# Second layer: one convolution tap behind each spread, convolutions shifted by half a step

## The diff under test

LAG goes from 3 to 2, and a block of the convolution is cut in two: the residual and taps 0 to 3 in the second half of step b + 2, taps 4 to 8 in the first half of step b + 3. Most spreads are followed by one tap. The wait for the activation of the next four rows moves from tap 0 to tap 3. `filters` goes to the end of the odd steps, `turn_filters` behind spread 2, `turn_split` behind spread 5. The last block goes to two PSUM banks that the half-size last step leaves free, so that its residual needs no wait. ScalarE and VectorE get matching orders.

```diff
-LAG = 3
+LAG = 2
...
+        last_conv_ps = psum[:, 1:4:2, :]
...
+        def conv_bank(b):
+            return conv_ps if b + 1 < NB else last_conv_ps
...
             def residual(b):
-                if b:
+                if b < 0:
+                    return
+                if b and b + 1 < NB:
                     pe.wait_ge(out_done, b)
...
             def conv_tap(b, t):
                 if t == 0:
-                    residual(b)
+                    pe.wait_ge(y_done, b + 1)
+                if t == 3:
                     pe.wait_ge(y_done, b + 2)
                     if b + 1 == NB:
                         pe.wait_ge(y_edge, 1)
...
             turn_split(0)
+            filters(1)
             pe.wait_ge(sel_cf_done, 1)
             for i in range(NS):
-                b, f = i - LAG, i // 2 + 1
-                opens = i % 2 == 0 and f < NF
-                if opens:
-                    filters(f)
+                before, b, f = i - LAG - 1, i - LAG, i // 2 + 1
+                even = i % 2 == 0
                 spread_filter(i, 0)
+                conv_taps(before, 4)
                 spread_filter(i, 1)
-                conv_taps(b, 0, 1)
+                conv_taps(before, 5)
                 spread_filter(i, 2)
+                conv_taps(before, 6)
+                if even and f < NF:
+                    turn_filters(f)
                 spread_filter(i, 3)
-                conv_taps(b, 2, 3)
+                conv_taps(before, 7)
                 spread_filter(i, 4)
+                conv_taps(before, 8)
                 spread_filter(i, 5)
-                conv_taps(b, 4, 5)
-                if opens:
-                    turn_filters(f)
-                spread_filter(i, 6)
-                conv_taps(b, 6)
-                spread_filter(i, 7)
-                conv_taps(b, 7)
-                spread_filter(i, 8)
                 if i + 1 < NS:
                     turn_split(i + 1)
-                conv_taps(b, 8)
-            for b in range(NS - LAG, NB):
-                for t in range(TAPS):
-                    conv_tap(b, t)
+                spread_filter(i, 6)
+                residual(b)
+                conv_taps(b, 0)
+                spread_filter(i, 7)
+                conv_taps(b, 1, 2)
+                spread_filter(i, 8)
+                conv_taps(b, 3)
+                if not even and f + 1 < NF:
+                    filters(f + 1)
+            conv_taps(NB - 2, 4, 5, 6, 7, 8)
+            residual(NB - 1)
+            conv_taps(NB - 1, 0, 1, 2, 3, 4, 5, 6, 7, 8)
...
                 if more and even:
                     filt_keep(f)
+                    filt_square(f)
                 if more and not even:
                     filt_split(f)
                     filt_split_mid(f)
-                if i:
-                    leaky(i - 1)
-                if more and even:
-                    filt_square(f)
-                if i < len(NORM["act"]):
-                    normalise(i)
+                if i > LAG:
+                    final(i - LAG - 1)
                 if more and even:
                     filt_sqrt(f)
                     filt_epsilon(f)
                 if i + 1 < NS:
                     stack_keep(i + 1)
-                if i >= LAG:
-                    final(i - LAG)
+                if i:
+                    leaky(i - 1)
+                if i < len(NORM["act"]):
+                    normalise(i)
             leaky(NS - 1)
-            for b in range(NS - LAG, NB):
+            for b in range(NB - 2, NB):
                 final(b)
...
                 tap(i, 0)
                 tap(i, 1)
-                tap(i, 2)
                 if more and not even:
                     split_residue(f)
+                tap(i, 2)
                 tap(i, 3)
                 if more and not even:
                     split_last(f)
                 tap(i, 4)
+                if more and even:
+                    square_sum(f)
                 tap(i, 5)
                 add(i, 5)
                 tap(i, 6)
+                if more and even:
+                    filter_reciprocal(f)
                 tap(i, 7)
                 if more and even:
-                    square_sum(f)
+                    filter_normalise(f)
                 tap(i, 8)
-                if more and even:
-                    filter_reciprocal(f)
-                if more and even:
-                    filter_normalise(f)
```

More of the change, by code:

```diff
@@ L527, in residual @@
                         r0 = SR * b + 2 + 2 * h
-                        mm = pe.matmul(conv_ps[C * h:C * h + C, s, :], ident32_sb[C * s:C * s + C, C * s:C * s + C],
+                        mm = pe.matmul(conv_bank(b)[C * h:C * h + C, s, :], ident32_sb[C * s:C * s + C, C * s:C * s + C],
                                        E[C * s:C * s + C, r0:r0 + 2, 1:1 + W], start=True, stop=False)
@@ L542, in conv_tap @@
                         r0 = SR * b + 2 * h + dy
-                        mm = pe.matmul(conv_ps[C * h:C * h + C, s, :], wconv_sb[C * s:C * s + C, t, :],
+                        mm = pe.matmul(conv_bank(b)[C * h:C * h + C, s, :], wconv_sb[C * s:C * s + C, t, :],
                                        Y[C * s:C * s + C, r0:r0 + 2, dx:dx + W],
@@ L792, in final @@
                     act.wait_ge(stored[b % OSLOTS], 32 * (b // OSLOTS))
-                act.activation(stage[:, b % OSLOTS], conv_ps, ACT.Identity, bias=bconv_c).then_inc(out_done, 1)
+                act.activation(stage[:, b % OSLOTS], conv_bank(b), ACT.Identity, bias=bconv_c).then_inc(out_done, 1)
             act.dma_start(mlpc[:, :], mlp).then_inc(mlp_in, 16)
```

## The program it belongs to

```python
def layer1(x):
    sf = einsum('bchw,kc->bkhw', x, Ws) + bs        # 9 spatial filter values a pixel
    sf = (sf - mean_k(sf)) / (std_k(sf) + 1e-10) * STD_SPATIAL
    h = relu(x.mean(axis=(2, 3)) @ W1.T + b1)
    cf = h @ W2.T + b2                              # 9 filter values a channel, normalised too
    out = 0
    for t in range(9):
        u, v = t // 3, t % 3
        out = out + xp[:, :, u:u + H, v:v + W] * cf[:, :, t] * sf[:, t:t + 1]
    out = where(out >= 0, out, 0.1 * out)
    out = conv3x3(out, Wc) + bc                     # 64 -> 64 channels, zero padding
    return x + out
```

## The kernel as it stood

| | before |
|---|---|
| time, median of 3 runs | 857.33 us (855.52 to 884.44) |
| time of the profiled execution | 855.47 us |
| its span, slowest core | 853.7 us (cores: 847.8 to 853.7) |
| TensorE matmul busy | 709.3 us, 83% |
| VectorE busy | 646.7 us, 76% |
| GpSimd busy | 649.1 us, 76% |
| ScalarE busy | 492.6 us, 58% |
| L1031 `tap`, VectorE | 264 full-size products, 1201 ns each |
| L543 `conv_tap`, TensorE | 2304 matmul records, 594 ns each |

### Profiler output for the unedited kernel

One profiled execution on the slowest core, in us unless ns is written; L12 is line 12 of the kernel. 1 busy time (PEld: TensorE's weight loads), 2 busy tenths in 40 slices (PEclk: granted clock), 3 DMA queues, 4 the chain that ended last, 5 costly groups with the idle time before them and its releaser, 6 DMA issues.

```text
span 853.7 us, 19739 instructions; the slowest of 8 cores (847.8 to 853.7 us)
## 1 busy us (share of the span) xinstructions
PE 709.3 (83%) x7951; PEld 367.9 (43%) x7951; DVE 646.7 (76%) x758; ACT 492.6 (58%) x1051; POOL 649.1 (76%) x453
## 2 busy tenths in 40 slices
PE   5788888888888877356988998899889988898886
PEld 2576676676667666112233332333233333333332
DVE  0667676767776775698798989888888888888950
ACT  2899999999999996324243434343534353324221
POOL 2277787888888786268789888988898889888880
PEclk9699998999999998555999999999999999999999
DMA  8633333344432120056568676867686768676762
GB/s 220 198 102 102 101 115 101 105 122 133 124 104 63 53 65 15 12 99 120 114 137 168 136 156 136 170 136 155 137 169 137 155 137 167 138 156 137 159 138 55
DMA packets 32724, 105.56 MB, mean 124 GB/s; under 512 B 4355, under 2 KB 4858, under 8 KB 30714
## 3 DMA queue, kind: packets, MB, share of 16 engines
q0 software_dynamic: 14256, 51.12, 31.9%
q1 hardware_dynamic: 18090, 52.97, 22.2%
q10 hardware_dynamic: 288, 0.21, 0.1%
HBM read 36.13 MB, written 16.78 MB: 62 GB/s over the span
## 4 chain that ended last, share of the span: by engine, by line
PE 31%; DVE 27%; ACT 20%; issue 13%; POOL 6%; DMA 2%; SPq 0%; DVEq 0%; ACTq 0%; POOLq 0%
DVE work L1031 12%; PE bank L543 12%; ACT work L690 6%; ACT work L664 5%; PE bank L446 4%; DVE bank L1031 4%; PE bank L528 4%; POOL work L1192 3%; PE bank L515 3%; DVE work L1039 3%; ACT work L793 2%; PE bank L479 2%; PE bank L378 2%; ACT work L671 2%; DMA image<-in_x 2%
## 5 line engine op out<-in xcount | busy, mean ns | idle before, releaser
L1031 DVE TENSOR_TENSOR work<-bank,image 128x1024 f32<-128x1024 f32 (+1 forms) x264 | 307.3, 1201 | 59.6 <-PE bank L515 59.5
L1242 POOL TENSOR_TENSOR work<-work 128x1024 f32<-128x1024 f32 (+1 forms) x99 | 248.2, 2507 | 61.6 <-DVE work L1039 58.3
L543 PE MATMUL bank<-image,l1c 64*64 64x512 f32 x2304 | 282.3, 594 | 0.0
L446 PE MATMUL bank<-work 128*64 128x128 f32 (+1 forms) x2304 | 152.7, 282 | 19.5 <-ACT work L690 19.5
L515 PE MATMUL bank<-work,sel_sf 54*64 54x512 bf16 x1170 | 112.6, 406 | 54.7 <-DVE work L1031 25.5
L446 PEld LDWEIGHTS bank<-work 128*64 128x64 f32 x2304 | 129.8, 147 | 53.1 <-ACT work L690 34.7
L690 ACT ACTIVATE work<-work 128x1024 f32<-128x1024 f32 x128 | 134.4, 1050 | 14.1 <-DVE work L910 7.1
L1192 POOL TENSOR_TENSOR work<-l0c,work 128x1024 f32<-128x1024 f32 x45 | 106.5, 2367 | 28.1 <-ACT work L684 22.2
L543 PEld LDWEIGHTS bank<-image,l1c 64*64 64x64 f32 x2304 | 83.2, 133 | 99.7 <-issue 84.5
L910 DVE TENSOR_TENSOR work<-l0c,bank 128x1024 f32<-128x1024 f32 x83 | 99.1, 1210 | 28.7 <-PE bank L446 27.5
L515 PEld LDWEIGHTS bank<-work,sel_sf 54*64 54x64 bf16 x1170 | 32.2, 107 | 187.1 <-DVE work L1031 93.3
(11 more groups left out here) (116 smaller groups left out, 847.4 us busy)
## 6 DMA issues: line engine op xcount, KB each, us to landing
work<-work POOLq DMA_DIRECT2D x96, 512.0 KB, 4.8
out<-work SPq DMA_DIRECT2D x64, 256.0 KB, 4.1
image<-in_x SPq DMA_DIRECT2D x15, 1024.0 KB, 7.7
work<-in_xt SPq DMA_DIRECT2D x51, 256.0 KB, 3.5
work<-in_xt SPq DMA_DIRECT2D x17, 288.0 KB, 4.5
image<-in_x SPq DMA_DIRECT2D x4, 256.0 KB, 6.2
work<-work POOLq DMA_DIRECT2D x3, 256.0 KB, 3.6
l1c<-in_l_const SPq DMA_DIRECT2D x1, 571.5 KB
```

What stands on the lines that cost most here:

```text
L446: mm = pe.matmul(low_ps[m % 2][C * s:C * s + C, out_lo:out_hi], xt_sb[:, NG * q + j, s, :], moving[s][:, lo:hi], start=(j == 0), stop=(j = ...
L543: mm = pe.matmul(conv_ps[C * h:C * h + C, s, :], wconv_sb[C * s:C * s + C, t, :], Y[C * s:C * s + C, r0:r0 + 2, dx:dx + W], start=False, s ...
L1031: dve.tensor_tensor(dst.rearrange("p (r w) -> p r w", w=W), spread.rearrange("p (r w) -> p r w", w=W), E[:, r0:r0 + rows_of(i), dx:dx + W] ...
L1242: pool.tensor_tensor(a, a, prod[DMA_PAIRS[k][0]][:, 0:n], ALU.add).then_inc(pool_done, 1)
```

## Expected

VectorE was taken to set the second layer's pace. Steps of 13.3 instead of 14.2 us save some 27 us over 31 steps, the pipeline's end about 6: sum 33 us, from 857.3 to 824 us, range 811 to 840.

## Timing with the edit

The edit cost 2.1% of the run time.

| | before | after |
|---|---|---|
| time, median of 4 runs | 856.42 us | 874.12 us |
| ratio, 95% interval | | 1.021 (1.018 to 1.024) |
| time of the profiled execution | 855.47 us | 873.19 us |
| its span, slowest core | 853.7 us | 871.4 us |
| from the first chain addition to the last, 32 steps | 453.5 us | 476.3 us |

That it is slower is clear; whether by more than 2% is not, as the interval begins at 1.018. The changed kernel was timed in this set alone.

The account below looks back on a forecast made before the run.

Parts of the forecast that it names:

- POOL ... allows near 12.7 us and should not bind first: GpSimd as next limit in the second layer: its wait for VectorE's addition leaves steps near 12.7 us, so VectorE binds first.
- the slack: GpSimd's wait for VectorE's addition in the profiled stretch before the change: 49.1 us, taken as about 1.6 us a step.
- Step time: Second-layer steps: one tap behind most spreads lets VectorE's products run unbroken, about 13.3 instead of 14.2 us, some 27 us over 31 steps.
- Spread and tap every 1.08 us: TensorE's pace in the half-size last step, less than one product of 1.16 us, so products should run unbroken.
- 0.3 to 0.5 left over: Loss left per step, in us, for two taps between spreads 7 and 8, the residual with tap 0, and filter matmuls.
- The end of the pipeline: After the loop: four taps and one residual move into it, two residual waits of about 1.23 us go; about 6 us.
- The strongest other side: TensorE meets new in-order waits at step borders, 1.5 us each, giving 865 us; any slower outcome had chance 0.04.

## Review

### Why the prediction was wrong

It said 824 us, faster by 33 us; the change made the kernel slower by 17.7 us (856.4 to 874.1, ratio 1.021).

The main cause of the measured outcome is the output store's new moment. In a step GpSimd issues three accumulating transfers, and its additions wait for them; it keeps its order, so additions and transfers form a ring. The change ends each convolution block in mid-step, so the store that follows the block starts about 6 us later against these transfers and runs between the first and the second. The second then lands 7.2 us after its issue instead of 4.9 (medians from 440 to 800 us), GpSimd waits for it, and VectorE waits for the additions that free its product buffers. With one line that holds the store back until the second transfer has landed, and all else of the change kept, the kernel took 826.0 us instead of 874.1. Without the stores of 30 of the 32 blocks it took 823.0 us (one execution).

- **GpSimd ("POOL ... allows near 12.7 us and should not bind first").** This is the step that failed. The prediction took all of GpSimd's waiting for VectorE's addition off the step of 14.2 us, and put the accumulating transfers and the stores at nothing. With VectorE faster, GpSimd did bind: it waited 80.3 us for transfers from 440 to 835 us, VectorE waited 51.1 us for GpSimd, and a step took 14.9 us. Two things were wrong in it. The smaller one is the slack: the 49.1 us in a stretch of 395 us, or 28 steps, are 1.8 us a step and not 1.6, and they were not all free. By the landing records of the kernel before, about 30 of the 47.5 us from 440 to 800 us came after the first transfer had landed, 1.2 us a step, which by this estimate leaves 13.0 us; the second transfer was used 0.1 to 0.6 us after its landing in every second step, where 0.1 means that GpSimd took it as soon as it landed, and 1.1 to 2.0 us after it in the others. The larger one is the store. Without stores GpSimd waited for transfers 26.4 us in 360 us, but VectorE for GpSimd only 7.6 us, and a step took 13.3 us; with the stores at their new moment the same waits were 74.5 and 45.6 us. The prediction did not ask when the stores start, although the change moves the copy that releases them.
- **Step time (13.3 instead of 14.2 us by one tap behind each spread).** The mechanism was right: VectorE's wait for spreads fell from 46.8 to 17.7 us from 440 to 835 us. Spread and tap every 1.08 us, which the prediction had from a half-size step, holds in full-size steps too (636.40 to 637.48 us with the store behind the second transfer). The size was right where the store does not interfere: with the store so placed the chain additions run from 372.8 to 802.9 us, 13.4 us a step. But in part by luck: the terms given, 11.6 us of products and addition, about 1 of filter work and 0.3 to 0.5 left over, make 12.9 to 13.1 us and not 13.3. In that run VectorE still waited 18.8 us for spreads and 11.2 us for GpSimd in 360 us, 0.7 and 0.4 us a step; the second of these had no term. These are the first lines of the additions, in the changed kernel and with the store so placed (shortest, median and longest duration in ns, first and last start in us):

```profile
L1050 DVE TENSOR_TENSOR work<-bank,work x33: 691/1225/1228, 371.6 to 847.9; 128x1024 f32<-128x1024 f32 x32, 128x512 f32<-128x512 f32 x1
```

```profile
L1051 DVE TENSOR_TENSOR work<-bank,work x33: 691/1225/1225, 372.8 to 802.9; 128x1024 f32<-128x1024 f32 x32, 128x512 f32<-128x512 f32 x1
```

- **The end of the pipeline (6 us).** Right in size: from the last chain addition to the end 29.4 us became 23.5, and the last residual waits for nothing. The wait before the residual ahead of it, which the prediction dropped as well, is still there with 0.81 us.
- **The strongest other side (new in-order waits on TensorE at step borders, 865 us).** A slower outcome was priced near the measured one, but by the wrong mechanism: VectorE's waits for TensorE fell, and the border with the filter matmuls costs about 1.0 us in every second step (the longest such wait is 1.0 us).
- **TensorE's clock**, which the prediction left out, is not the cause. Both kernels begin the second layer partly at the lower of its two levels (1.2 GHz; granted mean from 380 to 400 us 0.59 before and 0.53 after), so it is not full from 380 us on, as the text ahead of the prediction has it, but in the kernel before from 408.5 us on. In the changed kernel the granted clock is 0.91 in 480 to 520 and 680 to 720 us: for instance 0.50 from 497.8 to 501.2 and from 682.1 to 685.5 us, behind idle gaps of 2.53 and 2.46 us in which TensorE waited for VectorE. But from 520 to 680 us it is 1.00 and the steps are about 15 us long all the same; with the store behind the second transfer it is 1.00 from 440 to 800 us. The stretches at the lower level came with the idle time and went with it; what they added was not measured by itself.

```profile
520.00:680.00 160.00, 136.27 (x1388) 45.92 (x1380) 131.31 (x133) 62.09 (x86) 124.75 (x73) 1.00 0.71 142
680.00:720.00 40.00, 35.09 (x336) 12.48 (x336) 33.82 (x34) 16.09 (x20) 33.20 (x21) 0.91 0.68 138
```

These are two stretches of the changed kernel (us, busy time of PE, its weight loads, DVE, ACT and POOL, granted clock, DMA share, GB/s).

Not separated: how the 51 us divide between the move of the store and the loss of slack. The parts that the runs show are these. On the kernel before, whose ring had slack, a store held back onto the transfers cost 8.7 us (864.5 against 855.8), and stores left where they were cost nothing clear of noise (855.8 against 854.7). On the changed kernel, whose ring has hardly any, the store cost 3.0 us behind the second transfer, 30.5 us behind the third and 51.1 us at its own moment, each against the one execution without stores. So both are needed for the loss. Nor was it tried to interleave one tap behind each spread while keeping the blocks whole.

### What to carry to other kernels

A wait that ends with one engine is not all free time: a transfer can land just before it ends. Before an engine is made faster, look up when each transfer of the step lands and count only what is left behind it (here about 30 of 47.5 us for the first transfer, and in some steps nothing for the second). When a change moves the instruction that releases a store or a load, look where in the step the transfer now runs and which transfers are waited for there. If a ring has no slack, hold the transfer that nobody waits for back behind the last transfer that somebody needs soon: here one line was worth 48 us, and one transfer later it was worth only 21.

### What the runs showed of the hardware

- An accumulating transfer of 512 KB keeps the DMA engines busy for about 2.86 us when it runs alone (609.47 to 612.33 in the kernel before), and lands 4.8 us after its issue in the median. Two in flight at once took 6.3 us together, both beside the end of a store (627.89 to 634.21 in the changed kernel) and with no store at all (612.38 to 618.67 in the changed kernel without stores).
- A store of another queue that starts first holds them back. The second transfer of a step moved its first packet 1.6 us after its issue in the kernel before, 3.0 us in the changed kernel, 2.3 us there with half of each store and 1.8 us without stores (medians from 440 to 800 us). With the store behind the third transfer the first was asked for at 607.10 us and its first packet moved at 609.26, when the store was nearly done.
- In this kernel the loss rises faster than the size of the store: half of each store cost 16 us, all of it 51 us (the run with half and the run with none are one execution each).
